# A graph-attention and expert layer on one core: logit rows in two banks, third parts on GpSimd, and the seam to the expert slots rearranged

## What was changed

In stage one the transposes of a chunk go feature block by feature block, each released by its own low cut; the node logits are turned by a plain transpose, with the two halves added on VectorE; four of the eight adjacency conversions move into the product loop; the copies of the logit rows alternate between two banks; the third parts of tiles 3, 6, 9 and 12 are made on GpSimd. At the seam GpSimd's fifth low cut of an expert is gone and is made on VectorE after the routing, the scatter targets are computed earlier, the other low cuts go beside the first three slots, ScalarE makes 7 of the one-hot rows in place of 10, and TensorE gets products of constants in places where it would wait.

```diff
+LO_EARLY = 4
-            ROWS_AT = (4, 6, 8, 10)
-            OWN_AT = (2, 6, 8, 10)
+            ROWS_AT = (2, 3, 8, 9)
+            POOL_THIRDS = (3, 6, 9, 12)
+            OWN_AT = {1: (0, 1), 10: (2, 3)}
+            def own_bank(k):
+                return p_small if k % 2 else p_rows
...
+                    for t in POOL_THIRDS:
+                        pool.wait_ge(cut2, t + 1)
+                        pool.tensor_tensor(part(t, 2), rest[:, t % 2], part(t, 1), ALU.subtract).then_inc(sx_s, 1)
...
-                            dve.wait_ge(cut3, t - 1)
+                            dve.wait_ge(*third_done(t - 2))
...
+                    cut_lo(1)
                     statistics(3)
-                    cut_lo(1)
...
-                    convert((0, 1, 2, 3))
+                    convert((0, 1))
                     cut_lo(3)
-                    convert((4, 5, 6, 7))
+                    convert((2, 3))
-                    dve.tensor_copy(sd[:], p_sd).then_inc(sd_out, 1)
+                    dve.tensor_reduce(sd[:], p_sd.rearrange("p t a h -> p t h a"), AX.X, ALU.add).then_inc(sd_out, 1)
...
+                        if t in (2, 4):
+                            convert((5 + t // 2,))
-                        third_of(t)
+                        if t not in POOL_THIRDS:
+                            third_of(t)
...
-                        if k:
-                            pe.wait_ge(xlo_s, k * KF)
-                        for u in range(TC):
+                        for f in range(KF):
+                            if k:
+                                pe.wait_ge(xlo_s, (k - 1) * KF + f + 1)
+                            for u in range(TC):
...
-                            mm = pe.matmul(p_sd[:, t, :], rows[:, t * P:(t + 1) * P], fold[0:4 * H, :], start=True, stop=True)
+                            mm = pe.transpose(p_sd[:, t].rearrange("p a h -> p (a h)"), rows[:, t * P:(t + 1) * P], id_sb[0:4 * H, 0:4 * H])
...
-                    idle_products(bank(NT - 1), 4)
+                    idle_products(bank(NT - 1), 5)
+                    pe.wait_ge(*third_done(NT - 2))
+                    idle_products(bank(NT - 1), 6)
...
-                    pool.wait_ge(xn2_s, NC * TC - 2)
-                    early_lo(4)
...
+                            pe.wait_ge(x2_s, c * TC + 1)
+                            for _ in range(6):
+                                pe.matmul(p_m[:, 0, :], pick[:, 0, :], b4_rows[:], start=True, stop=True)
...
                     spread(0)
+                    for _ in range(3):
+                        pe.matmul(p_t[:, 3, :], pick[:, 0, :], s_rows3[:, 0:CH], start=True, stop=True)
...
-            ACT_ROWS = tuple(range(2, 32, 3))
+            ACT_ROWS = tuple(range(2, 30, 4))
...
-                    cut_lo(EARLY)
-                    cut_lo(EARLY + 1)
...
                     def beside(s):
+                        if s < E - LO_EARLY - 1:
+                            cut_lo(LO_EARLY + 1 + s)
                         if s == 0:
-                            cut_lo(EARLY + 2)
-                            targets()
                             dve.wait_ge(eb_in, 16 * E)
-                        elif s == 1:
+                        elif s == 2:
                             shares()
...
+                    targets()
+                    cut_lo(LO_EARLY)
                     lo(0, 0)
...
+                    idle_products(12)
                     pe.wait_ge(sc_step, AT_Q)
...
                     mm.then_inc(node_done, 1)
+                    idle_products(22)
...
+                        if isinstance(s, int) and s == 0:
+                            idle_products(6)
```

More of the change, by code:

```diff
@@ L154, in layer_kernel @@
             x_sum = sb(lay, "x_sum", [P, NC, KF], side="right")
-            fold = sb(lay, "fold", [P, 2 * H], side="right")
         xn = (xn_a, xn_b)
@@ L248, in layer_kernel @@
             p_small = ps(st, "p_small", [P, CH])
-            p_sd = p_small[:, 0:NT * 2 * H].rearrange("p (t h) -> p t h", t=NT)
-            p_wa = p_small[:, NT * 2 * H:NT * 2 * H + KF * 2 * H].rearrange("p (k h) -> p k h", k=KF)
+            p_sd = p_small[:].rearrange("p (t a h) -> p t a h", t=NT, a=2)
+            p_wa = p_small[:, 0:KF * 2 * H].rearrange("p (k h) -> p k h", k=KF)
             p_cs = p_small
@@ L283, in row_bank, with third_done @@
                 return (p_rows[:], p_wh[:, 0, :], p_wh[:, 1, :], p_rows[:])[k]
+            def third_done(t):
+                if t in POOL_THIRDS:
+                    return sx_s, 5 + POOL_THIRDS.index(t)
+                return cut3, sum(u not in POOL_THIRDS for u in range(t + 1))
+            def own_bank(k):
+                return p_small if k % 2 else p_rows
             def weight_bank(b):
@@ L392, in _ @@
                     dve.tensor_copy(id_bf[:], id_sb[:]).then_inc(part_s, 1)
-                    dve.tensor_tensor(fold[0:4 * H, :], id_sb[0:4 * H, 0:2 * H], id_sb[0:4 * H, 2 * H:4 * H], ALU.add).then_inc(walo_s, 1)
                     statistics(1)
@@ L421, in _ @@
                     dve.tensor_tensor(s_rest[:, 0], s_own, s_parts[:, :, 0:H], ALU.subtract).then_inc(part_s, 1)
+                    convert((4,))
                     dve.wait_ge(dtop_s, 1)
@@ L430, in _ @@
                     dve.wait_ge(ex_s, 2)
-                    dve.wait_ge(a0_read, NT // 2)
+                    dve.wait_ge(a0_read, 4)
                     product(0)
+                    convert((5,))
                     dve.wait_ge(arg_s, 1)
@@ L438, in _ @@
                     dve.scalar_tensor_tensor(arg[:, :, :, 1], q[:], ALPHA, m[:], ALU.mult, ALU.subtract).then_inc(arg_s, 1)
+                    dve.wait_ge(a0_read, 6)
                     rest_of(0)
@@ L478, in logit_rows @@
                         act.wait_ge(sr_s, k + 1)
-                        act.activation(s_rows3[:, k * CH:(k + 1) * CH], p_rows[0:96, :], ACT.Copy).then_inc(sr_out, 1)
+                        act.activation(s_rows3[:, k * CH:(k + 1) * CH], own_bank(k)[0:96, :], ACT.Copy).then_inc(sr_out, 1)
                     def first_of(t):
@@ L551, in turn @@
                     def turn(k):
-                        if k:
-                            pe.wait_ge(xlo_s, k * KF)
-                        for u in range(TC):
[L555 to L559, removed]
+                        for f in range(KF):
+                            if k:
+                                pe.wait_ge(xlo_s, (k - 1) * KF + f + 1)
+                            for u in range(TC):
+                                if f == 0 and k < NC - 1:
+                                    pe.wait_ge(xn_s, k * TC + u + 1)
+                                elif f == 0:
+                                    pe.wait_ge(xn3_s, u + 1)
                                 mm = pe.transpose(p_x[:, f, u * P:(u + 1) * P], xn[k % 2][:, u, f * P:(f + 1) * P], id_sb[:])
-                                if u == TC - 1:
-                                    mm.then_inc(xt_s, 1)
+                            mm.then_inc(xt_s, 1)
                     def logits(k):
                         if k == 0:
-                            pe.wait_ge(walo_s, 2)
+                            pe.wait_ge(walo_s, 1)
                         elif k == NC - 1:
@@ L598, in column_sum @@
                     def column_sum():
-                        pe.wait_ge(sd_out, 1)
+                        pe.wait_ge(sr_out, NC)
                         pe.wait_ge(sx_s, 4)
@@ L615, in own_rows @@
                             pe.wait_ge(part_s, 7)
+                        elif k == 1:
+                            pe.wait_ge(sd_out, 1)
                         else:
-                            pe.wait_ge(sr_out, k)
+                            pe.wait_ge(sr_out, k - 1)
                         for t in range(k * TC, (k + 1) * TC):
-                            mm = pe.matmul(p_rows[0:96, (t % TC) * P:(t % TC + 1) * P], s_parts[:, t, :], id_bf[:], start=True, stop=True)
+                            mm = pe.matmul(own_bank(k)[0:96, (t % TC) * P:(t % TC + 1) * P], s_parts[:, t, :], id_bf[:], start=True, stop=True)
                         mm.then_inc(sr_s, 1)
@@ L639, in _ @@
                         wh(t)
-                        if t in OWN_AT:
-                            own_rows(OWN_AT.index(t))
+                        for k in OWN_AT.get(t, ()):
+                            own_rows(k)
                         if t == NT - 2:
@@ L1238, in turn_norm @@
                             pe.wait_ge(e_lo, (c + 2) * KF)
+                        else:
+                            pe.wait_ge(x2_s, c * TC + 1)
+                            for _ in range(6):
+                                pe.matmul(p_m[:, 0, :], pick[:, 0, :], b4_rows[:], start=True, stop=True)
                         for i in range(TC):
@@ L1494, in cut_lo @@
                     def cut_lo(e):
-                        dve.wait_ge(ewhi_s, e - EARLY + 1)
+                        if e < EARLY:
+                            dve.wait_ge(ewhi_a_s, EARLY)
```

(36 more changed lines are left out.)

## The program it belongs to

```python
N, NFEAT, NHEADS = 2048, 512, 8            # nodes, features, heads of 64
def gnn(x, adj):                           # x is layer-normalised
    Wh = einsum('nf,hfd->hnd', x, W)
    e = leaky_relu((Wh @ a1)[:, :, None] + (Wh @ a2)[:, None, :], 0.2)
    att = softmax(where(adj > 0, e, -9e15))
    h = elu(einsum('hnm,hmd->hnd', att, Wh))
    out = relu(concat(h) @ W1.T + b1); out = relu(out @ W2.T + b2)
    out = relu(out @ W3.T + b3); return out @ W4.T + b4
def ffn(x):                                # x is layer-normalised
    p = softmax(maximum(x @ gate_W + gate_b, 1e-4))       # 8 experts
    w = maximum(p, 0.1); keep the top 2 of 8, divide by their sum
    return sum_e w_e * (x @ expert_W[e] + expert_b[e]) / 2
x = x + gnn(layernorm(x), adj)
x = x + ffn(layernorm(x))
```

## Baseline

| what | us |
|---|---|
| median of 3 runs (754.02 to 757.59) | 755.05 |
| the profiled execution | 753.34 |
| its span in the trace | 751.5 |
| TensorE busy | 677.4 (90%) |
| VectorE busy | 594.0 (79%) |
| ScalarE busy | 461.4 (61%) |
| GpSimd busy | 215.3 (29%) |

### Profiler output for the unedited kernel

One profiled execution on the slowest core, in us unless ns is written; L12 is line 12 of the kernel. 1 busy time (PEld: TensorE's weight loads), 2 busy tenths in 40 slices (PEclk: granted clock), 3 DMA queues, 4 the chain that ended last, 5 costly groups with the idle time before them and its releaser, 6 DMA issues. The chain is left out here.

```text
span 751.5 us, 14890 instructions
## 1 busy us (share of the span) xinstructions
PE 677.4 (90%) x5734; PEld 597.0 (79%) x5735; DVE 594.0 (79%) x956; ACT 461.4 (61%) x776; POOL 215.3 (29%) x204
## 2 busy tenths in 40 slices
PE   8797889999999999999999999799983599999940
PEld 6585749999999999999999999577752488888830
DVE  6969898888889999999989998778879663334466
ACT  4636589888889889888988983655566211111100
POOL 2220001212213322232321332123341356666520
PEclk9999999999999999999999999899996599999985
DMA  9500003111011111011020004961013145444499
GB/s 316 202 1 0 1 6 98 55 58 54 32 58 41 45 58 58 29 58 58 3 66 3 2 1 169 346 224 57 24 67 135 43 154 171 165 167 165 156 373 367
DMA packets 37022, 76.77 MB, mean 102 GB/s; under 512 B 4129, under 2 KB 5409, under 8 KB 36961
## 3 DMA queue, kind: packets, MB, share of 16 engines
q1 hardware_dynamic: 30720, 55.47, 20.9%
q0 software_dynamic: 6240, 20.45, 8.2%
HBM read 57.30 MB, written 18.61 MB: 101 GB/s over the span
## 5 line engine op out<-in xcount | busy, mean ns | idle before, releaser
L893 ACT ACTIVATE sg<-p_s,d_bias 128x512 fp8e4<-128x512 f32 x504 | 294.4, 742 | 41.1 <-PE p_s L1168 41.1
L1301 PE MATMUL p_acc<-uv,m 128*128 128x195 bf16 x2048 | 257.4, 248 | 0.2 <-DVE m L955 0.2
L1295 PE MATMUL p_acc<-uv,sg 128*128 128x195 bf16 x2048 | 257.3, 248 | 0.2 <-DVE sg L950 0.2
L1295 PEld LDWEIGHTS p_acc<-uv,sg 128*128 128x128 fp8e4 x2048 | 180.5, 98 | 4.5 <-DVE sg L950 0.6
L1301 PEld LDWEIGHTS p_acc<-uv,m 128*128 128x128 fp8e4 x2048 | 180.2, 97 | 0.6 <-DVE m L955 0.4
L786 POOL TENSOR_TENSOR sums<-sums,scale 128x520 f32<-128x520 f32 x32 | 45.0, 1408 | 321.4 <-DVE sums L966 321.4
L950 DVE SCALAR_TENSOR_TENSOR sg<-sg,adj 128x512 uint32<-128x512 uint32 x128 | 113.6, 888 | 2.3 <-ACT sg L893 1.3
L955 DVE TENSOR_TENSOR m<-sg,adj 128x512 uint32<-128x512 uint32 x128 | 103.2, 807 | 4.4
L1480 ACT ACTIVATE xt_hi<-p_t 128x512 fp32r<-128x512 f32 x39 | 23.3, 598 | 108.9 <-PE p_t L1662 108.9
L966 DVE TENSOR_REDUCE sums<-p_acc 128x130 f32<-128x390 f32 x128 | 69.2, 561 | 25.1 <-PE p_acc L1301 19.4
L1575 DVE TENSOR_TENSOR ring<-p_y,eb_bc 128x512 f32<-128x512 f32 x39 | 27.0, 691 | 70.9 <-issue 42.2
(11 more groups left out here) (268 smaller groups left out, 956.7 us busy)
## 6 DMA issues: line engine op xcount, KB each, us to landing
adj_in<-in_adj_t SPq DMA_DIRECT2D x28, 512.0 KB, 3.7
ew_raw<-in_expert_w SPq DMA_DIRECT2D x8, 1024.0 KB, 14.3
x<-in_x SPq DMA_DIRECT2D x4, 1024.0 KB, 8.4
xn_d<-num SPq DMA_DIRECT2D x4, 1024.0 KB, 4.4
back<-yn_d SPq DMA_DIRECT2D x4, 1024.0 KB, 11.5
back<-yn_d SPq DMA_DIRECT2D x8, 512.0 KB, 9.3
out_x<-x SPq DMA_DIRECT2D x16, 256.0 KB, 5.1
xs<-in_x SPq DMA_DIRECT2D x3, 1024.0 KB, 10.4
```

The source lines that it names most:

```text
L893: act.activation(sg[:, half % RH, g % GH, j, :], p_s[:, n % 2, :], ACT.Sign, bias=d_bias[:, t, h:h + 1], saturate=False).then_inc(sign_don ...
L1295: pe.matmul(p_acc[:, i, DXX // 2:DXX], sg[:, ring, g, j, here], uv[:, first + j, h, 1].rearrange("p k d -> p (k d)"), start=(first + j == ...
L1301: mm = pe.matmul(p_acc[:, i, 0:DXX // 2], m1[:, ring, g, j, here], uv[:, first + j, h, 0].rearrange("p k d -> p (k d)"), start=False, stop ...
```

## Expected

Stage one was taken as bound by a TensorE chain, then VectorE; the seam by a serial chain through VectorE, ScalarE and gathers. Gains of about 7 us and 3 us summed to 10: 745 us, range 738 to 751.5.

## Measured

The kernel now needs 1.7% less time.

| kernel | median, us | lowest to highest | runs |
|---|---|---|---|
| before | 755.04 | 754.02 to 757.59 | 4 |
| after | 742.72 | 741.06 to 743.43 | 4 |

The ratio is 0.9827 (95% interval 0.9811 to 0.9844): the change makes the kernel 12.3 us faster. The profiled execution of after took 741.06 us, its span is 739.2 us (751.5 before). TensorE is busy 680.3 us (92%), VectorE 595.9 (81%), ScalarE 459.8 (62%), GpSimd 221.7 (30%): nearly the same work in less time, so waits went.

What follows compares the result with a forecast made beforehand.

Steps and rivals of the forecast that it cites:

- VectorE's waits for TensorE: Stage one's loop: these waits, the longest 2.80 us, should shrink by about 3 us in sum with the second bank.
- The third parts on GpSimd: Stage one's loop: four third parts leave VectorE (-4.7 us); GpSimd needs some 2.3 us each, fitting before VectorE wants the buffer.
- new waits: Stage one: 1 us allowed for them, leaving a stage one gain of about 7 us.
- strongest other way: GpSimd's third parts hold VectorE, about 2 us each (+8); with late cuts stalling first slots by 5, about 756 us.
- The earlier chain: Stage one's start: plain transposes and chunks turned earlier bring the first product about 2.7 us sooner; four conversions entering cost about 2.6.
- the choice of experts: Seam: without GpSimd's low cut beside the tiny VectorE instruction on the scores, the choice ends about 1.3 us sooner.
- the one-hot rows: Seam: with seven rows on ScalarE and 25 on VectorE, they end about 1.4 us sooner.
- the gathers: Seam: no longer beside two low cuts, they gain 1 us.
- The first slot's products: First slot: a warmer clock gains up to 2 us, of which constant products ahead take about 1 back.
- TensorE's wait of 1.94 us ahead of the fifth slot: Slots: low cuts of 2.28 us beside slots 0 to 2 were to make VectorE late, costing about 2 us.

Runs made afterwards that it cites:

- the chain alone: Kernel before with only transposes by feature block, reordered statistics and cuts, plain-transpose node logits summed on VectorE, and conversions in the loop: 753.25 us, ratio 0.9955.

## Review

### Why the prediction held in sum, and where its terms were off

The forecast was 745 us, 10 us faster, with a range of 738 to 751.5; measured 742.72, 12.3 us faster. The direction, the sum and the place of the gain (7 us in stage one) were right, but two terms of stage one were mis-sized in opposite directions and cancelled, so that the sum fits this well is in part luck.

- **The main cause was counted too low.** The forecast let VectorE's waits for TensorE shrink by 3 us. In the kernel before, TensorE stood for 3.94, 1.31 and 2.27 us until ScalarE had copied the own logit rows out of their one bank, its granted clock then read 0.66 and 0.57 in the 4 us stretches after the first and third stop (stretches between the two levels of 1.2 and 2.4 GHz; 1.00 in between), and VectorE waited 1.75, 0.36 and 2.80 us for tiles of Wh, 4 to 7 us behind. In the change VectorE's waits for TensorE between the first product and attention sum to 1.18 us, where they summed to 6.17. With the two banks and their new places alone in the kernel before, first product to attention fell from 66.06 to 60.42 us, and the kernel took 747.86 us beside 756.11. This is the largest part of the gain. With the single bank kept, but the rows made after tiles 1, 7, 10 and 13 and copied at 2, 4, 7 and 9, it was 60.37 us, and 749.08 beside 756.62: the cause was where the rows stood in two engines' lists, and mending that needs no second bank. A second bank with the old places was not tried.
- **The third parts on GpSimd were the step that failed.** The forecast took 4.7 us off VectorE and allowed 1 us for new waits. Measured: nothing. With them back on VectorE the kernel took 743.31 us beside 742.72, and the loop from second product to attention 60.1 us beside 60.0. Each of the four GpSimd passes of 2.08 to 2.50 us held the VectorE remainder beside it, which took 1.97 to 2.64 us in place of 1.21 and ended 1.08 us after GpSimd's pass; the four lost 4.66 us in pitch (to the next instruction, over 1.13), where four third parts are 4 x 1.13 = 4.5. This is the mechanism that the forecast named as its strongest other way; it came, at 0.9 to 1.4 us each and not the 2 of the forecast. The forecast checked GpSimd's duration against the program's own wait for the buffer, and not against the instruction of VectorE that would run beside it. The Trainium skill, page "SBUF — State Buffer", section "Who interferes with whom", says that a VectorE instruction with two SBUF inputs contends with a GpSimd instruction that reads SBUF, and one with at most one SBUF input outside the two-port modes does not. By that rule the trace agrees: the remainder has both inputs in SBUF and was held, four times of four, while a product with its tile in PSUM ran its usual 1.21 us beside the same GpSimd pass.
- **The earlier chain was somewhat better than forecast.** Forecast 2.7 us for the first product, less 2.6 for four conversions that enter the loop. The first product starts at 45.10 to 46.23 us in the three traces with the old chain and at 41.46 to 42.66 in the five with the new, 3.5 us earlier in the mean. With the chain alone the loop from first product to attention took 67.70 us in place of 66.06, so the three conversions that stand behind the first product took back 1.64, and the kernel took 753.25 us beside 756.11.
- **The seam up to the first slot was right.** Forecast 1.3 us for the choice of experts, 1.4 for the one-hot rows, 1 for the gathers. From the last sums of attention to the last instruction on the scores it is 99.2 us after and 100.1 before (98.4 to 99.7 in three other runs with the new seam, 101.1 to 101.5 in three with the old); from there to the list of node numbers 16.04 in place of 17.58, within 0.02 in all eight traces; and from the list to the first slot 8.16 in place of 8.94. The instruction on the scores fell from 1.64 to 0.17 us once GpSimd's low cut was gone from beside it.
- **The slots came out near zero, as a sum of two real terms.** The first slot's products at a granted clock of 1.00 (2.4 GHz) in place of 0.50 (1.2 GHz) gained 14.09 - 11.84 = 2.25 us, where the forecast had 2 less 1 for the constants ahead of them. The constants are worth about that: without any of those that the change adds the kernel took 745.27 us, 2.5 more than after and 2.0 more than the run with the third parts moved back, whose slots are the same. Against it stands TensorE's wait of 1.94 us ahead of the fifth slot, for which the forecast had 2. It comes from the list of VectorE behind the first result: two low cuts of 2.28 us and the shares of the gate. With one low cut moved ahead of the first slot the wait vanished and the kernel took 740.08 us, 2.6 less than after (2.2 by the traces). In the run with the third parts moved back the same wait was 2.32 us, and the granted clock then read 0.72 and 0.85 in two stretches of 4 us, where the profiled execution of after kept 1.00. From one gathered tile's cut to the next it was then 7.22 us, in place of 3.2 elsewhere and 5.41 in after; so the wait can cost more than its length.

What stays open: the profiled execution before took 1.6 us longer in attention than the other seven traces, at a granted clock of 0.89 and 0.69 in its first 8 us where they show 1.00, and no run ties that to a part of the change; and the constants were taken out together, so which of them keep the clock was not tried.

### What to carry to other kernels

A wait shows where the time is lost, not where it is made: follow a VectorE wait for TensorE back through TensorE's own waits and its granted clock, and look for two in-order lists that meet at one buffer; moving the two calls apart did here by itself what it did together with a second buffer (60.37 and 60.42 us for the loop). Before work is given to GpSimd to relieve VectorE, look at which VectorE instruction will stand beside it and where its inputs lie: beside one with two inputs in SBUF, four passes moved were worth nothing. And work spread beside a pipeline's first rounds should be summed up by round: one 2.28 us cut too many between two results cost 2.2 to 2.6 us.

### What had not been expected of the hardware

GpSimd's issue of a gather took 0.97 us in the median, but 2.19 us (579.12) when it began during VectorE's low cut of 578.19 to 580.48 in the kernel after, and its scatter 3.12 us (592.12) during another; each ended 0.8 to 0.9 us after the cut. Those that had begun before a cut kept their 0.95 and 1.01 us (582.87 and 588.46). With two cuts in a row two of the gathers took 2.18 and 1.90. So in these traces a VectorE pass with two SBUF inputs also draws out the issue of GpSimd's DMA that begins during it. And the time of TensorE's standing is not all of its price: behind the stop of 3.94 us the granted clock was 0.66 over the next 4 us. Behind the wait ahead of the fifth slot it read 0.58 (wait of 1.95 us) and 0.72 (2.32 us) in two runs and 1.00 (1.94 us) in a third.
